# A graph network kernel: four of fourteen search chunks in phase one, two tiles a group

### Which function is being tuned?

```python
h = jnp.maximum(_layernorm(x), 0.0)
x = x + _L0_gnn_ref(h, src, dst, attr3, attr10, weight, W1, W2)   # segment_sum(edge_ftr, dst, N)
h = jnp.maximum(_layernorm(x), 0.0)
x = x + _L1_gnn_ref(h, [src, dst], Wq, Wk, Wv, Wout)
# in _L1_gnn_ref, per head:
#   s = (Q[dst] * K[src]).sum * scale ; softmax of s over the edges with one dst
#   out = segment_sum(softmax * V[src], dst) ; mean over heads ; @ Wout
```

### What was edited?

Phase one now searches four chunks (56 tiles), two tiles in each group: the products of both tiles go in one run behind the group's sixth product, into two areas of the same PSUM bank (now also over the columns that the turned attributes and the hidden products used before), and ScalarE counts both behind its second multiplication. There are four step masks in phase one, every seventh group, and four DMAs for them. Five chunks (numbers 4 to 8) remain beside the scans, and five (9 to 13) beside the first five of the seven blocks. GpSimd finds 56 tiles decoded behind phase one in place of 28.

```diff
@@ -85,20 +85,21 @@
     BW = NB * GA
     NBLK = NG // NB
 
-    S1 = NG // CT
+    S1 = NG // PAIRS
+    PER_GROUP = 2
     C1 = S1 + 5
     STEPS = NCHUNK - C1
     D2 = len(SLICE1) + 2
     PER = -(-(ND - D2) // NBLK)
     DRAIN = 3
-    assert NBLK * NB == NG and STEPS == NBLK and S1 * CT == NG and PER == 1
+    assert NBLK * NB == NG and 0 < STEPS < NBLK and S1 * CT == NG * PER_GROUP and PER == 1
 
     def slices_of(j):
         return range(D2 + j * PER, min(D2 + (j + 1) * PER, ND))
 
 
     MARKS = (0, 10, 18, NG - 2, NG)
-    SPREADS = (1, CT + 1)
+    SPREADS = tuple(c * PAIRS + 1 for c in range(NG // PAIRS))
     assert len(SPREADS) == S1
 
     LEAD1 = 4
@@ -367,9 +368,9 @@
         found_in = [sums, turn[1]]
         parts_at = [bank[:, 2 * T:2 * T + 8].rearrange("p (m j) -> p m j", j=2) for bank in found_in]
 
-        early_in = small[:, P + GA * HID:P + GA * HID + T]
-        early_parts = small[:, P + GA * HID + T:P + GA * HID + T + S1 * CT]
-        assert P + GA * HID + T + S1 * CT <= 512
+        early_in = [small[:, j * T:(j + 1) * T] for j in range(PER_GROUP)]
+        early_parts = small[:, PER_GROUP * T:PER_GROUP * T + S1 * CT]
+        assert PER_GROUP * T + S1 * CT <= 512
 
         is_last_p = part(small, 0, T)
         holds_p = part(small, T, T)
@@ -852,11 +853,14 @@
                 act.wait_ge(s_vmix, g + 1)
                 nc.scalar.activation(gate[:, 0], outs[:, :, 0:VU], ACT.Tanh).then_inc(s_tanh, 1)
 
-            def count_early(t):
-
-                act.wait_ge(s_diff1, t + 1)
-                nc.scalar.activation(below[:, t % 4], early_in, ACT.Sigmoid, bias=bias_q[:, t:t + 1], scale=256.0,
-                                     accum_out=greater[:, t:t + 1]).then_inc(s_cnt1, 1)
+            def count_early(g):
+
+                act.wait_ge(s_diff1, g + 1)
+                for j in range(PER_GROUP):
+                    t = g * PER_GROUP + j
+                    last = nc.scalar.activation(below[:, t % 4], early_in[j], ACT.Sigmoid, bias=bias_q[:, t:t + 1],
+                                                scale=256.0, accum_out=greater[:, t:t + 1])
+                last.then_inc(s_cnt1, 1)
 
             def keep_run(g, b):
                 act.wait_ge(s_run, g + 1)
@@ -962,7 +966,8 @@
                 for d in slices_of(j):
                     dense_deviation(d)
                 dst_deviation(j)
-                compare(C1 + j, range(PAIRS))
+                if j < STEPS:
+                    compare(C1 + j, range(PAIRS))
 
             def src_square(g, b):
                 act.wait_ge(s_bc, g + 1)
@@ -1144,13 +1149,18 @@
                     pe.wait_ge(s_vmix, g)
                 sum_tiles(first_half, HID // 2, 0, FIRST).then_inc(s_sumA, 1)
 
-            def search_early(t):
-                pe.wait_ge(s_S, t // CT + 1)
-                pe.wait_ge(s_hid, min(t + 2, NG))
-                of = steps[:, t % CT * P:(t % CT + 1) * P]
-                nc.tensor.matmul(early_parts[:, t:t + 1], of, one_col[:], start=True, stop=True)
-                nc.tensor.matmul(early_in, of, dhi[:], start=True, stop=False)
-                nc.tensor.matmul(early_in, of, dlo[:], start=False, stop=True).then_inc(s_diff1, 1)
+            def search_early(g):
+                pe.wait_ge(s_S, g // PAIRS + 1)
+                pe.wait_ge(s_hid, min(g + 2, NG))
+                if past(g, 0):
+                    pe.wait_ge(s_cnt1, g)
+                for j in range(PER_GROUP):
+                    t = g * PER_GROUP + j
+                    of = steps[:, t % CT * P:(t % CT + 1) * P]
+                    nc.tensor.matmul(early_parts[:, t:t + 1], of, one_col[:], start=True, stop=True)
+                    nc.tensor.matmul(early_in[j], of, dhi[:], start=True, stop=False)
+                    mm = nc.tensor.matmul(early_in[j], of, dlo[:], start=False, stop=True)
+                mm.then_inc(s_diff1, 1)
 
             def group(k, b):
                 g = k * 2 + b
@@ -1594,7 +1604,7 @@
                 if past(c, S1):
                     dve.wait_ge(s_diff, (c - S1) * PAIRS)
                 elif past(c, 0):
-                    dve.wait_ge(s_diff1, c * CT)
+                    dve.wait_ge(s_diff1, min(c * PAIRS, NG))
                 v.tensor_scalar(steps[:], vb[:], first_dst[:, 0:1], None, ALU.is_ge).then_inc(s_S, 1)
 
             dve.wait_ge(s_w2, 16 * N_STACKS)
@@ -1605,8 +1615,8 @@
                 next1, next2 = fits(g + 1), fits(g + 2)
                 multiply(g, b, 0)
                 multiply(g, b, 1)
-                if g % CT == 0:
-                    search_steps(g // CT)
+                if g % PAIRS == 0:
+                    search_steps(g // PAIRS)
                 if past(g, NG - DRAIN):
                     halve_rest(g - 1)
                 if next1:
@@ -1658,7 +1668,7 @@
 
             def take_early():
 
-                dve.wait_ge(s_cnt1, S1 * CT)
+                dve.wait_ge(s_cnt1, NG)
                 v.tensor_copy(found_i[:], greater[:, 0:S1 * CT])
                 v.tensor_copy(found_pad[:, 1], early_parts)
 
@@ -1798,15 +1808,16 @@
                 dst_centre(j)
                 if past(j, 0):
                     dst_scale(j - 1)
-                    decode(C1 + j - 1)
-                search_steps(C1 + j)
+                    if j <= STEPS:
+                        decode(C1 + j - 1)
+                if j < STEPS:
+                    search_steps(C1 + j)
                 for d in slices_of(j):
                     dense_variance(d)
                 dst_variance(j)
                 for d in slices_of(j):
                     dense_scale(d, drec_p)
                     dense_add(d)
-            decode(NCHUNK - 1)
             dst_scale(NBLK - 1)
             src_scale = stat_d[:, 3, :]
 
```

### What did one profiled run look like?

One profiled execution on the slowest core, in us unless ns is written; L12 is line 12 of the kernel. 1 busy time (PEld: TensorE's weight loads), 2 busy tenths in 40 slices (PEclk: granted clock), 3 DMA queues, 4 the chain that ended last, 5 costly groups with the idle time before them and its releaser, 6 DMA issues.

```text
span 1342.8 us, 15843 instructions
## 1 busy us (share of the span) xinstructions
PE 815.2 (61%) x4531; PEld 625.9 (47%) x4531; DVE 926.8 (69%) x1666; ACT 862.5 (64%) x2448; POOL 807.4 (60%) x796
## 2 busy tenths in 40 slices
PE   0247878786877878787730212413147787788872
PEld 0135656565656656575610111202126676676662
DVE  4667787687887886867640527666549988888873
ACT  0356978788787887878530323737338877778871
POOL 6576766666666666760057357675734666656664
PEclk9997776777868687777855555555559989989896
DMA  5112312112122121210040113333100000000000
GB/s 123 17 41 51 81 28 52 36 44 85 32 56 67 40 68 41 61 41 2 28 178 16 51 49 91 102 98 93 34 8 6 9 9 9 10 9 9 9 9 7
DMA packets 41913, 60.36 MB, mean 45 GB/s; under 512 B 18705, under 2 KB 32325, under 8 KB 41572
## 3 DMA queue, kind: packets, MB, share of 16 engines
q1 hardware_dynamic: 13464, 46.79, 11.0%
q0 software_dynamic: 25184, 12.32, 5.4%
q10 hardware_dynamic: 3180, 0.26, 0.2%
HBM read 40.33 MB, written 19.37 MB: 44 GB/s over the span
## 4 chain that ended last, share of the span: by engine, by line
ACT 29%; PE 27%; DVE 13%; another core or an unknown queue 12%; issue 11%; DVEq 4%; DMA 1%; POOL 1%; SPq 1%; ACTq 0%; POOLq 0%
PE sums L1124 12%; ACT h1d_or_products L841 7%; ACT features_or_rows L1005 3%; ACT below L938 3%; PE tens L1115 2%; DVE h1d_or_products L1496 2%; PE tens L1119 2%; ACT L853 2%; ACT L993 1%; PE tens L1241 1%; ACT L976 1%; PE turnB L1271 1%; ACT agg_or_stacks L829 1%; PE tens L1257 1%
## 5 line engine op out<-in xcount | busy, mean ns | idle before, releaser
L707 POOL DMA_INDIRECT x_rows<-in_x,src_index x196 | 204.6, 1044 | 139.4 <-PE tens L1119 77.7
L734 POOL DMA_INDIRECT out_dram<-agg_or_stacks,scatter_index x196 | 195.2, 996 | 145.2 <-ACT agg_or_stacks L1012 90.4
L727 POOL DMA_INDIRECT agg_or_stacks<-run_sums,sum_row_index x196 | 202.2, 1032 | 105.1 <-issue 58.2
L707 POOL DMA_INDIRECT x_rows<-in_x,dst_index x196 | 201.3, 1027 | 59.8 <-issue 55.2
L1124 PE MATMUL sums<-h1d_or_products,ident 128*128 128x192 f32 x848 | 200.1, 411 | 3.6 <-DVE h1d_or_products L1489 3.6
L1496 DVE TENSOR_TENSOR h1d_or_products<-tens,hid 128x768 f32<-128x768 f32 x140 | 131.2, 952 | 100.9 <-PE tens L1119 82.0
L1124 PEld LDWEIGHTS sums<-h1d_or_products,ident 128*128 128x128 f32 x848 | 191.9, 252 | 7.0 <-issue 4.1
L841 ACT ACTIVATE h1d_or_products<-tens,hid 128x48 f32<-128x48 f32 x896 | 174.8, 331 | 4.6 <-remote 2.5
L1204 PE MATMUL sums<-one_column,steps_and_stats 128*128 128x1 f16 x96 | 19.0, 198 | 171.0 <-issue 76.1
L1204 PEld LDWEIGHTS sums<-one_column,steps_and_stats 128*128 128x128 f16 x96 | 12.3, 128 | 189.4 <-issue 83.7
L938 ACT ACTIVATE below<-sums,bias_of_src 128x196 bf16<-128x196 f32 x96 | 39.8, 419 | 86.3 <-remote 57.2
(11 more groups left out here) (349 smaller groups left out, 2379.2 us busy)
## 6 DMA issues: line engine op xcount, KB each, us to landing
src_everywhere<-src_by_columns SPq DMA_DIRECT2D x14, 896.0 KB
xin<-in_x SPq DMA_DIRECT2D x27, 449.5 KB
out_dram<-xin SPq DMA_DIRECT2D x27, 449.5 KB
x_rows<-in_x,src_index POOLq DMA_INDIRECT x196
x_rows<-in_x,dst_index POOLq DMA_INDIRECT x196
run<-run_sums SPq DMA_DIRECT2D x1, 3136.0 KB
agg_or_stacks<-run_sums,sum_row_index POOLq DMA_INDIRECT x196
out_dram<-agg_or_stacks,scatter_index POOLq DMA_INDIRECT x196
```

Source lines behind the costliest of these rows:

```text
L707: nc.gpsimd.indirect_dma_start(xs[:, t, side, :], None, x, bass.IndirectOffsetOnAxis(ap=idx[:, t:t + 1], axis=0)).then_inc(s_gath[g % LEAD ...
L727: nc.gpsimd.indirect_dma_start(aggr[:, t, :], None, rs, bass.IndirectOffsetOnAxis(ap=ridx[:, t:t + 1], axis=0)).then_inc(s_rsg[t // GA], 16)
L734: nc.gpsimd.indirect_dma_start(out, bass.IndirectOffsetOnAxis(ap=sidx[:, t:t + 1], axis=0), aggr[:, t, :], None, bounds_check=N - 1, oob_i ...
```

### How fast was the old version?

| | before |
|---|---|
| time, median of 3 runs | 1337.87 us (1331.22 to 1344.64) |
| the profiled execution: its own time, and its span | 1344.86 us, 1342.8 us |
| busy: TensorE (PE), VectorE (DVE), ScalarE (ACT), GpSimd (POOL) | 815.2, 926.8, 862.5, 807.4 us |
| busy from 300 to 400 us, in phase one: PE, DVE, ACT, POOL | 76.07, 78.69, 80.76, 67.41 us, granted clock 0.76 |
| busy from 700 to 800 us, behind it: PE, DVE, ACT, POOL | 14.47, 23.77, 19.60, 55.93 us, granted clock 0.50 |
| busy from 1100 to 1200 us, attention: PE, DVE, ACT, POOL | 81.10, 87.03, 78.42, 59.37 us, granted clock 0.93 |

### What was predicted before the run?

Bound in phase one by TensorE and ScalarE in turn, then up to attention by the chunk chain (VectorE builds steps, TensorE and ScalarE count, VectorE decodes). 1337.9 - 21 + 9 = about 1326 us, range 1306 to 1348 us.

### Did it help?

The edit saved 0.82% of the run time.

The changed kernel took 1326.44 us in the median of 16 runs (1322.26 to 1332.31), the kernel before 1339.54 us on the same chip (16 runs, 1326.62 to 1350.47): a ratio of 0.9918, 95% interval 0.9892 to 0.9945. Timed once more on another chip the ratio was 0.9967 (0.9926 to 1.0009). The gain is 0.3 to 0.8%, and the runs of the kernel before spread more widely than the gain. Medians are of all runs, but ratios leave out runs more than 1.5% above the fastest of their kernel (four of 23 of the kernel before on that other chip, four of ten of the kernel without its last gathers further down), so a ratio need not be the quotient of two medians.

What follows compares the result with a forecast made beforehand.

Steps and rivals of the forecast that it cites:

- Two chunks fewer behind phase one: Blocks six and seven run without a chunk: 16 us less, and 2 us less for the last decode and step mask.
- The strongest way to the other side: Before the scans, 28 more gathers lengthen the stall by 35 us: 1361 us; chance of over 1% slower 0.20.
- The start of attention, 3 us: At attention's slow start: the gathers end earlier, which may take 3 us off.
- Phase one, 9 us more: In phase one's 28 groups: one more count costs 0.3 us a group, 8 us; with two more step masks 9.
- -21 and +9: Whole kernel: -21 us for all that is saved behind phase one, +9 us for the work added in phase one.

Runs made afterwards that it cites:

- the second pair: Profiles of the kernel before and the changed kernel, no edit, on a third chip: 1338.19 against 1328.28 us, ratio 0.9967.

### Why was the prediction right, and where its sum was not?

**The main cause of the outcome.** The change makes the kernel at most slightly faster (0.9918, 0.9892 to 0.9945; 0.9967 with an interval that reaches 1 on another chip), because its two large effects, -33.1 us in the seven blocks of layer norms and +34.2 us in the scans before them, cancel. What is left of the gain in that pair of traces stands at the start of attention: from the clearing of its buffers to its first long scan the kernel before took 34.9 us, the changed one 20.7 us, and GpSimd's last gather of the running sums ended at 974.1 us in place of 990.6. While that run of gathers lasts, results of TensorE can reach ScalarE and VectorE late, here by 12 us, and in nine profiles the stretch is short (20.5 to 22.3 us) exactly where the last gather ends at most 9 us behind the clearing:

| kernel profiled | end of the last gather, from the clearing, us | start of attention, us |
|---|---|---|
| before, two profiles | +22.0, +21.4 | 34.9, 28.6 |
| before, two late chunks not searched | +36.5 | 40.5 |
| before, last 14 of 196 gathers left out | -7.9 | 22.3 |
| changed, two profiles | +9.0, +4.0 | 20.7, 20.5 |
| changed, gathers of the first 56 tiles left out | +4.0 | 20.9 |
| changed, second tile of each group not searched, two profiles | +7.8, +7.8 | 20.5, 20.5 |

Two runs point the same way in their times. With nothing changed but the last 14 gathers left out, the kernel before took 0.992 (0.9873 to 0.9966) of its time; the quotient of the medians of all runs is 0.9956. With the search of two late chunks left out and all gathers kept, it reached the clearing some 17 to 21 us earlier, lost most of that at the start of attention, and took 0.9954 (0.9915 to 0.9993). This is support and not proof that the start of attention carries the net gain: in the second pair of profiles it gave back 8.1 us, while scans and blocks together lost 10.6 and phase one gained 3.6.

**Two chunks fewer behind phase one, 18 us.** The size was right and the place where it ends was not. The term was two blocks without a chunk, 16 us, and 2 us for the last decode and mask. Left out of the kernel before, two chunks were worth 17 to 21 us up to the clearing. In the changed kernel the blocks took 33.1 us less (25.9 in the second pair), but the scans 34.2 us more (36.5), so of this term nothing was left at the clearing: 295.1 us from phase one to there before, 296.1 after (290.5 and 301.1 in the second pair). Most of the 33.1 us is waiting: VectorE waited 38.4 us for counts in the blocks before, in three waits, and 10.2 us after, in one.

**The strongest way to the other side, 35 us more before the scans are done.** The worry was that 28 more gathers in one unbroken run would stretch the slow counting before the scans are done. It was held to be the less likely case, and it happened: +34.2 us. The 56 tiles already decoded let GpSimd gather without a break from 680 us on, and with that run a chunk came to be counted at two tiles per 16 us; VectorE waited 66.8 us for one decode. Without the gathers of those 56 tiles the stretch took 112.7 us in place of 185.0 and the kernel 1266.11 us, 50 us under the kernel before on its chip. The kernel was not slower, because the blocks gave back more than the 16 us they were put down for, and the start of attention more than its 3 us.

**The start of attention, 3 us.** The mechanism was named (the gathers end earlier) and put at 3 us; it measured 14.2 and 8.1 us. The trace before had the line that shows it, a wait of 16.34 us of ScalarE that ended 4 us behind the last gather.

**Phase one, 9 us more.** The term was 0.3 us a group for TensorE's wait for one more count of ScalarE, and the added step masks. That wait was seen: TensorE's wait for the counts before it turns the next attributes grew from 18.4 to 30.9 us in all. But phase one did not get longer: it was 4.4 us shorter in one pair of profiles, 3.6 in the other. With the second tile's work taken out, the changed kernel took 1327.88 us against 1328.28 us on one chip, so the second tile is hidden. Why phase one got shorter stays open. The 816 recorded summing products of 192 columns took 399 ns each in place of 411, 7 us in all, at a granted clock of 0.78 in place of 0.77 from 60 to 640 us (398 and 407 ns, 0.79 and 0.74, in the second pair). The page "TensorE: Matmul & The Clock Gate" of the Trainium skill, section "What's actually happening", calls the throttled state the default that activity releases; the trace agrees in the large, with a granted clock of 0.93 where TensorE was busy 81 of 100 us and 0.50 where it was busy 14 of 100. That the extra products raised it in phase one was not shown: without the second tile's it was 0.78 as well.

**The sum.** 1326 us was predicted and 1326.44 measured, and that is luck. Four of the terms, the scans put at nothing among them, were off by 11 to 34 us, and they cancelled: predicted -21 and +9, measured in the trace -4.4, +34.2, -33.1, -14.2 and -0.6. Some 5 us of the 18.2 between the two profiles are spread: the profiled execution of before took 1344.86 us, its median was 1339.54. The chances leaned to a gain of over 1% (0.46, against 0.34 for a change within 1%); both ratios measured lie within 1%.

**What stays open.** Why the hand-over from TensorE is slow in some runs of gathers and for some us after, and prompt in others. The runs show that the long ones are tied to the gathers: with 56 of them left out, the longest in the search fell from 31 to 18.4 us. In the long waits of the search the trace lists no packet of an instruction queue and little DMA traffic; around the last gather of the kernel before, from 978 to 995 us, it lists two such packets, in the same wait of the kernel without its two late chunks none. The page "SBUF — State Buffer" of the Trainium skill, section "Who interferes with whom", holds that TensorE and ScalarE never wait on anyone for a port of SBUF; that speaks against the ports, and no run here shows the path that carries the delay. Whether spacing the gathers would free it was not tried. Nor is it shown why the changed kernel's net gain differs from chip to chip.

### What carries over to other kernels?

Work moved ahead of a stage also changes what the stage's other engines start with: here 28 more decoded tiles gave GpSimd a longer unbroken run of gathers, and that run slowed the search that was to be relieved. When a chain's waits have no visible releaser, line up their ends with what another engine finishes just before; a wait that ends 4 us behind the last gather says more than its share in the table. Line up also when the producer had finished: the wait of the consumer can be half of the real delay when two buffers are under way. And a sum that comes out right proves no term of it: compare the stretches one by one, and time a kernel without a term beside the kernel with it on one chip.

### What did the runs show of the hardware that was not expected?

While GpSimd issued indirect gathers every 1.25 us without a wait between them and VectorE was idle, results of TensorE were taken by ScalarE up to 31 us after they were ready, and the delay grew along the run (2.5, 6.7, 14.4, 30 us), with the DMA engines busy 8% of that time. The first hand-overs of the same run took at most 0.04 us, and five in a row at 861 to 865 us as well, in the middle of another run, with VectorE busy 11.9 of 13 us; with the first 56 gathers out, the longest took 18.4 us. ScalarE's signal to TensorE was not delayed. The delay outlasted the last gather by up to 12 us, for nine of them with no DMA traffic at all. At the start of attention ScalarE's waits of 16.3 and 22.2 us ended 4.3 and 4.6 us behind the last gather, and VectorE waited 19.9 us for TensorE in the same way. Between chips the same kernel differed more than between versions: the kernel before took 1339.5, 1316.6 and 1338.2 us in the median on three chips.
